# A two-block image transformer on one core: last pass in six stages, sampling by products of hat weights

## What was changed

Pass A: the inverse square root for the cosine norms leaves POOL (a power) and is done on DVE by a shift of the bits and three Newton steps; ORDER_A is another. Pass B is no longer a loop over groups of three images but one unrolled sequence over 15, with three input buffers, four PSUM banks and a lag of two images before the maximum is taken. Pass C: the attention stage is split into b (scores and their maxima, at the round of k) and a (softmax, values, projection, gate), the experts keep stage e; ORDER_C is another; the input of the next image is fetched one round early. Sampling: DMA copies the hat weights (f32) from DRAM so that partition (r, c) holds the row weights of r and the column weights of c; DVE multiplies the two, and TensorE multiplies the image by the product, in tiles of 32 columns.

```diff
-ORDER_A = "afafpfaafprfrarpp"
-ORDER_C = "eeaoeeaeaoeaeeoaeaosaeeeooeaeokekoasseosaasaosaaaoooskas"
+ORDER_A = "apfaffapfrarpfapr"
+ORDER_C = "aaokakoaaaoboeboaesbaesbokeoeabsebeobssesaoeboeessabooaes"
+HBUFS = 3
+YBANKS = 4
+BLAG = 2
-BEHIND_C = dict(o=0, s=1, k=2, a=3, e=4)
+BEHIND_C = dict(o=0, s=1, k=2, b=2, a=3, e=4)
# POOL, pass A
-                for t in range(TILES):
-                    g.tensor_tensor(rn[:, t].rearrange("p a h -> p (a h)"), ss[:, t, :], neghalf[:, 0:2 * HEADS],
-                                    ALU.pow).then_inc(S("a_rn"), 1)
# DVE, pass A
+                own.link(v.tensor_scalar(sums, sums, 1e-24, None, ALU.max))
+                own.link(v.tensor_scalar(root.bitcast(I32), sums.bitcast(I32), 1, None, ALU.arith_shift_right))
+                own.link(v.tensor_scalar(root.bitcast(I32), root.bitcast(I32), -1.0, float(0x5F3759DF), ALU.mult, ALU.add))
+                for _ in range(3):
+                    own.link(v.scalar_tensor_tensor(half, root, -0.5, root, ALU.mult, ALU.mult))
+                    own.link(v.tensor_tensor(half, half, sums, ALU.mult))
+                    own.link(v.scalar_tensor_tensor(root, half, 1.5, root, ALU.add, ALU.mult))
# DVE, pass B
-            with dve.Fori(1, GROUPS + 1) as i:
-                for u in range(GIMG):
-                    if u == 0:
-                        w("y2", 0)
...
+            for n in range(QIMG + BLAG):
+                if n < QIMG:
+                    h0 = hb[:, n % HBUFS].rearrange("p m n -> p (m n)")
+                    if n >= HBUFS:
+                        w("y2", n - HBUFS + 1)
...
+                if n >= BLAG:
+                    w("y2_sb", n - BLAG + 1)
+                    v.tensor_reduce(gm2[0:C, n - BLAG:n - BLAG + 1], y2all[:, n - BLAG, :],
                                     AX.X, ALU.max, apply_absolute_value=True).then_inc(S("b_gm"), 1)
# SP, pass C: hat weights out, and spread
-                for slot in range(6):
-                    src = xn_dram[ROW_PARTS[slot]].rearrange("(r c) k -> r c k", c=SIDE)
-                    sp.dma_start(rows[SIDE * slot:SIDE * slot + SIDE, :, :], src).then_inc(S("c_rows_in"), 16)
...
+                for axis in range(2):
+                    sp.dma_start(hat_dram[axis].rearrange("r g q -> g r q"), hat[:, axis, :]).then_inc(S("c_hat_out"), 16)
+                w("xst", 0)
...
+                for odd in range(2):
+                    src = bass.AP(hat_dram.tensor, hat_dram.offset + SIDE * row + odd * part, [[0, SIDE // 2], [row, SIDE], [1, part]])
+                    sp.dma_start(hatx[:, gs_].rearrange("p g q -> p (g q)"), src).then_inc(S("c_hat_in%d" % odd), 16)
+                    for t in range(TILES):
+                        src = bass.AP(hat_dram.tensor, hat_dram.offset + t * (SIDE // 2) * row + odd * part, [[row, SIDE // 2], [0, SIDE], [1, part]])
+                        sp.dma_start(haty[:, t, gs_].rearrange("p g q -> p (g q)"), src).then_inc(S("c_hat_in%d" % odd), 16)
# DVE, pass C, sampling
-                    v.tensor_tensor(samp[:, k % 2], ps[:, 1, :].rearrange("p (a c) -> p a c", c=GC),
-                                    hx.to_broadcast([P, 2 * SIDE, GC]), ALU.mult).then_inc(S("c_mul"), 1)
-                    w("mul", k + 1)
-                    ins = v.tensor_reduce(xs[:, t, 2 * GC * b:2 * GC * (b + 1)].rearrange("p (g k) -> p g k", g=2),
-                                          samp[:, k % 2].rearrange("p (g c) k -> p g k c", g=2), AX.X, ALU.add)
+                for g in range(DG):
+                    if g % 3 == 0:
+                        w("hat_in%d" % (g // 3), 48)
+                    x = hatx[:, g:g + 1, :].to_broadcast([P, TILES, TOK])
+                    v.tensor_tensor(haty[:, :, g, :], haty[:, :, g, :], x, ALU.mult).then_inc(S("c_mul"), 1)
# PE, pass C, sampling
-                        ins = mm(ps[:, 1, TOK * (g % 2):TOK * (g % 2) + TOK], hatst[:, g, cols(t)], rows[:, :, GC * g:GC * g + GC])
+                for odd in range(2):
+                    w("mul", 3 * (odd + 1))
+                    for t in range(TILES):
+                        for b in range(DG // 2):
+                            ins = mm(ps[32 * b:32 * b + 32, 1, 0:TOK], xz[:, t, b, odd, :], haty[:, t, DG // 2 * odd + b, :],
+                                     t == 0 and odd == 0, t == TILES - 1 and odd == 1)
```

More of the change, by code:

```diff
@@ L32 @@
 BF16 = mybir.dt.bfloat16
+I32 = mybir.dt.int32
 ALU = mybir.AluOpType
@@ L189, in build_program @@
         hat = sb("hat", [C, 2, TOK])
[L190 to L199, removed]
+        xz = sb("xz", [P, TILES, DG // 2, 2, 2 * GC])
+        haty = sb("haty", [P, TILES, DG, TOK])
+        hatx = sb("hatx", [P, DG, TOK])
         sc = sb("sc", [P, TILES, EXPERTS])
+        gl = sb("gl", [P, TILES, EXPERTS])
         scm = sb("scm", [P, TILES])
@@ L267, in build_program @@
                 x2t=1, y1=1)
[L268 to L272, removed]
+        signals("b_", "dve", cl=QIMG, gm=QIMG)
+        signals("b_", "act", h=QIMG, y2_sb=QIMG)
+        signals("b_", "pe", y2=QIMG)
+        signals("c_", "sp", x_in=16, hat_out=32, hat_in0=48, hat_in1=48, out=16)
+        signals("c_", "dve", ycl=1, xadd=1, var=1, xn=1, cvar=1, cn=1, hat=1, mul=DG, nm=12, parts=1,
                 on=2, x3=1, var3=1, xn3=1, gsub=1, acc=2)
-        signals("c_", "pool", rstd=1, xnp=1, crstd=1, hatp=1, va=1, split=1, rstd3=1)
-        signals("c_", "act", xnt=1, qpad=1, q_new=1, cg=1, tnt=1, tanh=1, hatx=1, xst_sb=1, k_sb=1, v=1,
+        signals("c_", "pool", rstd=1, crstd=1, xz=1, va=1, split=1, rstd3=1)
+        signals("c_", "act", xnt=1, qpad=1, q_new=1, cg=1, tnt=1, tanh=1, xst_sb=1, kv_sb=2,
                 copies=1, qt_sb=2, kt_sb=2, q2t_sb=2, exp=12, ot=3, ont=1, x3t_sb=1, gexp=1, h=8)
-        signals("c_", "pe", yt=1, xt=1, qc=1, q=1, conv=1, tt=1, offs=1, hxt=1, t3=6, xst=1, kv=1,
+        signals("c_", "pe", yt=1, xt=1, qc=1, q=1, conv=1, tt=1, offs=1, xst=1, kv=2,
                 qt=2, kt=2, s=12, q2t=2, st=12, pv=12, otr=2, ontp=1, proj=1, x3t=1, gate=1, h1=8, y=2)
@@ L358, in build_program @@
         DSETUP = 28
-        PZERO = 16
+        PZERO = 15
         PSETUP = PZERO + 6
@@ L426, in offsets_c @@
                 settle(sp, "sp")
[L427 to L430, removed]
+                sp.dma_start(xraw[:, :, :], x1_dram[bass.ds(i * TOK, TOK), :].rearrange("(t p) c -> p t c", p=P)).then_inc(S("c_x_in"), 16)
+                for _ in range(ORDER_C.count("o") - 2):
+                    yield
+                w("hat", 1)
@@ L459, in split_c, with scores_c @@
             def split_c(i):
-                for _ in range(3):
+                for _ in range(ORDER_C.count("k")):
+                    yield
+            def scores_c(i):
+                for _ in range(ORDER_C.count("b")):
                     yield
@@ L497, in _ @@
                 setup(g.memset(t[:], 0.0))
-            setup(g.memset(rows[:], 0.0))
-            setup(g.memset(hatst[:], 0.0))
+            setup(g.memset(xz[:], 0.0))
             setup(g.memset(bias3[:], 0.0))
@@ L614, in offsets_c @@
                     yield
-                w("hat_out", 0)
-                w("hat", 1)
+                w("xst", 0)
+                w("xn", 1)
                 settle(pool, "pool")
-                yield from parts(own, hat[:, 0, :], hatr[:], lambda k: hatp[:, k, :], S("c_hatp"))
+                for odd in range(2):
+                    ins = g.tensor_copy(xz[:, :, :, odd, GC * odd:GC * odd + GC],
+                                        f_xn[:].rearrange("p t (b a k) -> p t b a k", a=2, k=GC)[:, :, :, odd, :])
+                ins.then_inc(S("c_xz"), 1)
                 yield
             def sample_c(i):
-                for _ in range(8):
+                for _ in range(ORDER_C.count("s")):
                     yield
@@ L633, in split_c, with scores_c @@
                 yield
+            def scores_c(i):
+                for _ in range(ORDER_C.count("b")):
+                    yield
             def attend_c(i):
-                values_in(waits(pool, "c_", i), kept(i, 3).rearrange("p t (h c) -> p t h c", c=HD), S("c_va"))
-                for _ in range(16):
+                w = waits(pool, "c_", i)
+                w("pv", 0)
+                w("kv_sb", 2)
+                settle(pool, "pool")
+                g.tensor_copy(va[:, :, :, 0:HD], kept(i, 3).rearrange("p t (h c) -> p t h c", c=HD)).then_inc(S("c_va"), 1)
+                for _ in range(9):
+                    yield
+                w("var3", 1)
+                power("s", "c_rstd3")
+                for _ in range(ORDER_C.count("a") - 9):
                     yield
             def experts_c(i):
[L641 to L645, removed]
+                for _ in range(ORDER_C.count("e")):
                     yield
-            run_pass(pool, ORDER_C, BEHIND_C, o=offsets_c, s=sample_c, k=split_c, a=attend_c, e=experts_c)
+            run_pass(pool, ORDER_C, BEHIND_C, o=offsets_c, s=sample_c, k=split_c, b=scores_c, a=attend_c, e=experts_c)
```

(126 more changed lines are left out.)

245 lines of the change are left out of this document (96 added, 149 removed).

## The program it belongs to

```python
# block 0: shifted-window attention (12 heads, 8x8 windows, cosine scores with a learned bias), residual
x = x + window_attention(layernorm(x))
# block 0 MLP, signs of the weights, activations scaled by the absolute maximum of groups of 3 images
y = quantize(einsum(layernorm(x), sign(W1 - mean)) + b1)     # scale needs the maximum over 3 images
y = quantize(einsum(gelu(y), sign(W2 - mean)) + b2)          # again
x = x + y
# block 1: deformable attention
q  = xn @ w_q
t  = gelu(layernorm(conv3x3_grouped(q)))                     # 6 groups of 16 channels
pos = tanh(t @ w_offp) * side / 2 + grid                     # per group and pixel a place (row, column)
xs = bilinear_sample_zero(xn, pos)
k, v = xs @ w_k, xs @ w_v
x = x + softmax(q k^T / sqrt(8)) v @ w_o                      # 12 heads, 256 x 256 scores
# block 1 MLP: 4 experts of 96 -> 384 -> 96, the best two weighted per token
x = x + sum_e gate[e] * (gelu(xn @ w1[e]) @ w2[e])
```

## Where the time went without the edit

| what | value |
|---|---|
| median of 3 runs | 1283.46 us (1283.24 to 1286.93) |
| the profiled execution | 1291.71 us, its span 1289.9 us |
| PE, DVE, ACT, POOL busy | 906.5, 753.7, 597.0, 404.8 us |
| mean granted TensorE clock | 0.815 of full speed |
| pass A: first and last start of the norm powers on POOL (two per image) | 59.8 and 352.0 us |
| pass B: first and last start of its second evictions on ACT | 405.5 and 446.5 us |
| pass C: first and last start of an image's clamp on DVE, its first step | 449.3 and 1097.7 us |

### Its profile

One profiled execution on the slowest core, in us unless ns is written; L12 is line 12 of the kernel. 1 busy time (PEld: TensorE's weight loads), 2 busy tenths in 40 slices (PEclk: granted clock), 3 DMA queues, 4 the chain that ended last, 5 costly groups with the idle time before them and its releaser, 6 DMA issues.

```text
span 1289.9 us, 26081 instructions
## 1 busy us (share of the span) xinstructions
PE 906.5 (70%) x8998; PEld 636.9 (49%) x8998; DVE 753.7 (58%) x2165; ACT 597.0 (46%) x1259; POOL 404.8 (31%) x525
## 2 busy tenths in 40 slices
PE   0156676675765544467887888888789878887786
PEld 0045555554543333344664565466456646654544
DVE  2146656656543424365867777777768777766342
ACT  0145655655644500125446644654554465546542
POOL 4177767767720010212122211222121122211100
PEclk9996866867766855557988988998998899888887
DMA  3100000000000000111001101100110110000000
GB/s 99 17 8 13 9 9 12 8 10 11 7 6 3 3 19 18 29 31 27 14 26 29 26 15 31 29 17 21 34 28 8 31 29 21 17 26 5 4 4 3
DMA packets 51853, 24.46 MB, mean 19 GB/s; under 512 B 37977, under 2 KB 49802, under 8 KB 51818
## 3 DMA queue, kind: packets, MB, share of 16 engines
q1 hardware_dynamic: 51818, 24.01, 7.4%
HBM read 16.10 MB, written 7.88 MB: 19 GB/s over the span
## 4 chain that ended last, share of the span: by engine, by line
issue 23%; PE 19%; DVE 10%; POOL 4%; ACT 2%; DVEq 0%; POOLq 0%; ACTq 0%
PE ps L1240 17%; DVE nm L920 3%; DVE samp L896 1%; PE ps L1245 1%; POOL srstd L516 1%; DVE xs L899 1%; POOL hatr L592 1%; ACT stackt L1042 1%; POOL hatp L595 1%; DVE b_xn L714 1%; PE ps L1543 0%; ACT b_xnt L1216 0%; POOL hatp L591 0%; POOL hatp L594 0%; PE ps L1394 0%
## 5 line engine op out<-in xcount | busy, mean ns | idle before, releaser
L1042 ACT COPY stackt<-ps 128x768 bf16<-128x768 bf16 x192 | 142.7, 829 | 58.0 <-PE ps L1245 57.6
L1240 PE MATMUL ps<-b_xnt,we 128*128 128x256 f32 x384 | 141.7, 486 | 14.9 <-ACT hb L1224 14.3
L1240 PE MATMUL ps<-stackt 53*64 53x64 bf16 (+3 forms) x2304 | 110.8, 241 | 56.6 <-ACT stackt L1042 25.5
L552 POOL TENSOR_TENSOR rn<-ss,neghalf 128x24 f32<-128x24 f32 x32 | 132.7, 4163 | 42.6 <-DVE ss L749 42.6
L1224 ACT ACTIVATE hb<-ps 128x512 f32<-128x512 f32 (+1 forms) x128 | 63.0, 492 | 169.3 <-PE ps L1240 169.2
L920 DVE TENSOR_REDUCE nm<-ps 128x2 f32<-128x512 f32 x192 | 121.9, 685 | 32.0 <-PE ps L1240 27.6
L516 POOL TENSOR_TENSOR prstd<-pveps,neghalf 128x2 f32<-128x2 f32 x48 | 42.8, 892 | 308.2 <-DVE pveps L709 300.8
L1198 ACT ACTIVATE prob<-ps 128x512 f32<-128x512 f32 x192 | 104.2, 594 | 32.0 <-PE ps L1240 31.8
L1240 PEld LDWEIGHTS ps<-we,hb 128*128 128x128 f32 x768 | 109.1, 218 | 7.2 <-issue 4.1
L1240 PE MATMUL ps<-we,hb 128*128 128x96 f32 x768 | 108.0, 298 | 0.9 <-ACT hb L1224 0.8
L1240 PEld LDWEIGHTS ps<-stackt 53*64 53x64 bf16 (+3 forms) x2304 | 45.0, 114 | 128.7 <-issue 59.1
(11 more groups left out here) (229 smaller groups left out, 1633.3 us busy)
## 6 DMA issues: line engine op xcount, KB each, us to landing
rows<-xn_scratch SPq DMA_DIRECT2D x96, 48.0 KB, 2.0
hatst<-hat_scratch SPq DMA_DIRECT2D x96, 48.0 KB, 2.1
xn_scratch<-xnp SPq DMA_DIRECT2D x48, 48.0 KB, 1.8
hat_scratch<-hatp SPq DMA_DIRECT2D x16, 144.0 KB, 1.9
xraw<-x_scratch SPq DMA_DIRECT2D x16, 96.0 KB, 2.0
out<-acc SPq DMA_DIRECT2D x16, 96.0 KB, 1.8
we<-in_we SPq DMA_DIRECT2D x1, 768.0 KB
xin<-in_x SPq DMA_DIRECT2D x16, 48.0 KB, 1.7
```

What stands on the lines that cost most here:

```text
L552: g.tensor_tensor(rn[:, t].rearrange("p a h -> p (a h)"), ss[:, t, :], neghalf[:, 0:2 * HEADS], ALU.pow).then_inc(S("a_rn"), 1)
L1042: return a.copy(stackt[:, x, :, P * t:P * t + P], bank_bf(bank))
L1240: return m.matmul(o, l, r, start=start, stop=stop)
```

## A guess before measuring

The prediction took pass A as bound by a ring through POOL, pass B by DVE and PE alternating, pass C by PE's work. It summed 1283 - 50 - 13 - 58 = 1162 us, between 1105 and 1220 us.

## Measured

Change in run time: -13.7%.

The change makes the kernel faster: 1107.72 us median of four runs (1103.8 to 1109.34) against 1283.35 us, a ratio of 0.863 (95% interval 0.859 to 0.867). The profiled execution has a span of 1107.2 us.

What follows compares the result with a forecast made beforehand.

Steps and rivals of the forecast that it cites:

- PE's work sets the round: Pass C: PE, busy 84% or 37 us of each 44.3 us round, sets the round, with some 7 us of waits.
- 6.3 us less on DVE: Pass C, sampling: six multiplications of about 0.65 us replace 10.2 us of work on DVE, 6.3 us less.
- 40.3 us were forecast: Pass C, full rounds: 40.3 us expected, 4 us less over 12 full rounds, 48 us less in all.
- A lighter sampling on TensorE: Pass C, sampling: TensorE was to save perhaps 1.5 us.
- 10 us forecast: Pass C, fill and drain: 10 us less, since the drain holds less attention.
- 50 us forecast: Pass A: 3 us less per round over 16 rounds and the fill, 50 us less.
- the power on POOL bounds the pass: Pass A: a ring through POOL sets rounds of some 19.2 us; the two powers take 8.3 us per image.
- The forecast of 16 us per image: Pass A: rounds of 16 us, with DVE at 11.6 + 2 and PE at 12.7 us of work per round.
- 13 us forecast: Pass B: unrolled, it should drop from about 49 us to 36, 13 us less.
- The late hat weights that the forecast named as the danger: Pass C: late hat weights or PE blocked by the order, rounds of 50 us, about 1292 us; chance of slower 0.03.

## Looking back

### Why the time fell by 176 us where 121 were forecast

**The main cause.** Three quarters of the gain, 137 of 183 us between the two profiled spans, lie in pass C: 69 us in its full rounds (44.3 to 37.8 us) and 67 us in its fill and drain. The full rounds needed two parts of the change together for all of their gain: VectorE's lighter sampling, and the attention split over two rounds with the new order. VectorE's relief gave nothing in the old stages and order; in the new ones half of the gain or nearly all of it is lost when the same work is put back, by its place:

| full round of pass C, us: undisturbed (mean of eleven) | sampling's reductions on DVE | without them |
|---|---|---|
| five stages, old order | 44.3 (44.6) | 44.2 (45.5) with the reductions left out; 45.9 (47.8) with the new sampling |
| six stages, new order | 43.7 (44.9), put back behind the multiplications; 41.0 (40.7), elsewhere | 37.8 (38.9) |

The lower left field has the new sampling with six reductions added; the old sampling itself in the new order was not run, nor were the six stages apart from their order, so how much each would give by itself stays open.

**Pass C, the mechanism.** The prediction said that PE's work sets the round, and that 6.3 us less on DVE would give 4 us of round. The sampling did become lighter as forecast (686 ns per multiplication, 0.65 us forecast; the reductions of 1017 ns gone), but the step from DVE's work to the round fails: in the old order 5.5 us less of it gave nothing. What set the round there was not isolated. In the new order the relief counts, by its place: six reductions put back behind the multiplications cost 95 us, because there they lie on a ring of hat weights, 15.6 us of transfers, multiplications, and the next hat weights on the same in-order engine; put back at the start of the attention stage they cost 26 us of pass C instead of 93. The step that PE's work sets the round fails as well, though PE is busy 95% of it after the change: with 6% of the work left out (35.9 to 33.6 us, fewer taps of the convolution) the round only went from 37.8 to 37.1 us. By the Trainium skill, Perfetto Trace Analysis, section Identifying the Most-Contended Engine, matmul busy time is not a good measure of how near TensorE is to its roofline. The run with fewer taps agrees as far as it goes: 2.3 us less work per round, 0.7 us less time.

**Pass C, full rounds.** 40.3 us were forecast and 37.8 measured. Of the 6.5 us gained, 5.3 are idle time of PE (7.2 us per round before, 1.9 after, with PE busy 66.99 and 75.95 of 80 us) and 1.2 are PE's own busy time, 37.1 to 35.9 us. A lighter sampling on TensorE had been forecast for the latter (1.5 us), and it is there in part: its matmuls and transposes took 34.3 us of eleven rounds before and 23.4 after, 1.0 us per round. The experts' two layers took 2.2 us less per round, at a faster clock, and the attention's matmuls 2.2 us more. The experts' first layer took 471 ns per matmul in 740 to 960 us before and 400 ns after, at a granted clock of 0.91 to 0.95 of full speed (2.4 GHz) before and 0.96 to 1.00 after. What raises the clock was not isolated; it came with fewer idle stretches of PE. In the Trainium skill, TensorE: Matmul & The Clock Gate, section What's actually happening, the throttled state is the default and activity releases it; the runs agree in sense: before the change PE was busy 84% of 880 to 960 us and was granted 0.95, after it 94% and 1.00.

**Pass C, fill and drain.** This is the term that was mis-sized most: 10 us forecast, 67 us measured (28.5 in the first four rounds and 45.3 from the last image's start, less the 6.5 us of the one full round in it). The fill doesn't need the new stages: with the new sampling and the early fetch in the old order it fell by 23.7 us, of 28.5. It isn't DVE's reductions either, as leaving them out of the old kernel gave 3.8 us (154.3 from 158.1); PE's busy time in the fill is the same before and after (86.6 and 86.2 us), so what went is idle time. Sampling and fetch were not tried apart. The end does need the new stages with their order: with the new sampling in the old order it stayed at 197 us, and with six stages it is 147 to 161 us in every run, heavy DVE work or not. From the last image's first step to the end PE was busy 151.6 of 192.2 us before, at a clock of 0.82, and 127.4 of 146.9 us after, at 0.97, for nearly as many matmul records (1044 and 1016): over half of the gain there is PE's busy time, and what raised the clock was not isolated.

**Pass A.** 50 us forecast, 27.5 measured. That the power on POOL bounds the pass and that Newton steps on DVE relieve it was wrong for the old order: with the Newton steps in it an image takes 19.6 us (19.2 with the power, before). The two parts of the change again count only together: the new order with the power takes 25.2 us, as the last copies of the split of q and k then stand behind the two powers in POOL's queue, and with Newton steps 17.7 us. The forecast of 16 us per image took DVE's work at 13.6 us; it was 14.0 us (79.28 of 100 us, times 17.7), so the work was right and the room around it was not.

**Pass B.** 13 us forecast, 18.6 measured: the evictions run from 378.0 to 400.6 us, 405.5 to 446.5 before. The mechanism fits the profile, where DVE and PE had waited in turn in groups of three images: PE was busy 25.7 of 41.0 us and is now busy 21.3 of 22.5 us, DVE 82% of it. So 14 us of that stretch are idle time and 4 are PE's busy time, at a granted clock of 0.82 before and 0.96 after, which the forecast did not count. The forecast also took the pass at 49 us; from its first of these evictions to the start of pass C it took 43.8. The unrolling, the buffers and the lag were not tried apart.

**The sum and the risk.** Pass C brought 78.6 us and pass B 5.6 us more than forecast, pass A 22.5 us less; together they give 62 us by the spans of the two profiled executions, which differ by 183 us where the medians differ by 176. 1107.7 us lies 2.7 us inside the lower end of 1105 to 1220, and it lies inside by luck: had pass A gained what was forecast, the two others being as they are, the time would be 1085 us. The late hat weights that the forecast named as the danger are real: DVE waits for them 6.6 us per round (39.4 us in six rounds), yet in the new order the rounds became shorter all the same.

### What to carry to other kernels

In a software pipeline of in-order engines, busy shares don't tell what a part is worth: take the work away in the old order, and put it back in the new one, before crediting it. Follow the ring that an image's data closes through transfers and one engine's program order; here work inside it cost 5.9 of its 6.1 us, and the same work elsewhere in the round 3.2. A changed order of stages and a changed instruction mix belong together (in pass A each alone made an image slower, 25.2 and 19.6 us against 19.2; in pass C the lighter sampling alone gave nothing), and fill and drain of a pipeline of 16 images can be worth as much as its steady rounds.

### What the runs showed of the hardware that was not expected

- The same matmuls (128x256 f32, the experts' first layer) took 400 to 514 ns in full rounds, 740 to 960 us, by the kernel that they stood in: 400 ns after the change (PE busy 95%, granted clock 0.98), 401 ns with the reductions at the start of the attention stage (93%, 0.93), 416 ns with them behind the multiplications (87%, 0.94), 471 ns before (84%, 0.93), 506 ns with the reductions left out of the old kernel (85%, 0.89), 514 ns with the new sampling in the old order (83%, 0.90). Neither PE's share nor the mean clock of the stretch orders them alone.
- The spreading transfers: the first half, 1.18 MB by the shapes of the diff, landed after 10.2 us, with the second half already issued behind it, and the mean busy share of the 16 DMA engines in such a stretch of the kernel with the reductions put back was 0.54 (138 GB/s). The Trainium skill, DMA: Bandwidth & Descriptors, section Rules for kernel authors, says that an outermost dimension of fewer than 16 confines a DMA to at most as many engines. The sources here have an outermost dimension of 8, and 0.54 is near to half the engines; another shape was not tried.

```profile
730.50:741.00 10.50, 10.00 (x103) 6.53 (x99) 3.03 (x19) 10.13 (x21) 1.90 (x5) 1.00 0.54 138
```

- A small load issued behind these transfers on the same queue takes long: the fetch of an image (96 KB) lands 15.9 us after its issue, by the issues of DMA on the page of the kernel after, and 2.0 us before. That it waits for them is read from the order (it is issued at 738.4 us, the last of the six transfers by 737.0 us); another queue was not tried.

```profile
xraw<-x_scratch SPq DMA_DIRECT2D x17, 96.0 KB, 15.9
```
